# A transformer layer on eight cores: row statistics taken ahead of the normalization, more weight chunks quantized in the projections, output sums evicted by ScalarE, an even weave of feed-forward matmuls

**Profiler page.** The page is one execution under the profiler, slowest core; times in us unless marked ns, Lnnn a source line. Parts: engine busy times, 40 slices in busy tenths (PEclk is TensorE's granted clock), DMA queues, the critical chain, the costliest instruction groups (busy, mean ns, idle before and its releaser), DMA issues.

```text
span 4576.9 us, 71771 instructions; the slowest of 8 cores (4534.1 to 4576.9 us)
## 1 busy us (share of the span) xinstructions
PE 4239.4 (93%) x25984; PEld 2524.2 (55%) x25984; DVE 2298.6 (50%) x3278; ACT 1745.7 (38%) x1856; POOL 461.2 (10%) x526
## 2 busy tenths in 40 slices
PE   6897987799799999999999978799999999999998
PEld 3343433344345666666666634366666666666665
DVE  4266875677642677777777547554004400440040
ACT  3311122321115899999999810130023003300300
POOL 1131432113130000000000000000100010001010
PEclk9898998989899999999999989899999999999999
DMA  9458653675653455555554588856655665566554
GB/s 239 122 149 219 159 154 100 172 189 131 174 130 108 120 131 189 162 171 166 168 170 159 150 230 235 228 170 197 206 151 151 201 211 145 170 179 195 162 192 147
DMA packets 260499, 778.73 MB, mean 170 GB/s; under 512 B 65232, under 2 KB 126240, under 8 KB 214848
## 3 DMA queue, kind: packets, MB, share of 16 engines
q1 hardware_dynamic: 166640, 580.71, 41.4%
q0 software_dynamic: 31504, 117.66, 12.7%
q10 hardware_dynamic: 62016, 75.77, 5.1%
HBM read 641.97 MB, written 174.06 MB: 178 GB/s over the span
## 4 chain that ended last, share of the span: by engine, by line
PE 74%; DMA 9%; DVE 8%; issue 4%; SPq 3%; ACT 2%; POOL 0%; DVEq 0%; ACTq 0%; POOLq 0%
PE psum L919 18%; PE psum L903 15%; PE psum L774 12%; PE psum L826 10%; PE psum L800 9%; PE psum L771 6%; PE psum L814 3%; DMA acc_h<-acs_d 2%; DMA qin<-w1h 2%; SPq L654 2%; DMA xn_h<-xnb 1%; DVE bst L1127 1%; DVE qam L1150 1%; DVE an L1334 1%; DVE qin L1165 1%
## 5 line engine op out<-in xcount | busy, mean ns | idle before, releaser
L1028 ACT ACTIVATE pt<-psum,cneg 128x1024 bf16<-128x1024 f32 x1024 | 1088.3, 1114 | 95.9 <-PE psum L800 93.1
L919 PE MATMUL psum<-g,w2t 128*128 128x512 bf16 x4096 | 892.4, 381 | 13.3 <-DMA w2t<-w2q 10.9
L919 PEld LDWEIGHTS psum<-g,w2t 128*128 128x128 bf16 x4096 | 589.5, 144 | 315.9 <-issue 23.7
L903 PE MATMUL psum<-xlt_b,w1t 128*128 128x512 bf16 x2048 | 442.7, 379 | 0.0
L1074 ACT ACTIVATE g<-psum,b_s 128x512 bf16<-128x512 f32 x210 | 144.1, 687 | 634.3 <-PE psum L903 486.8
L903 PEld LDWEIGHTS psum<-xlt_b,w1t 128*128 128x128 bf16 x2048 | 295.2, 144 | 146.8
L774 PE MATMUL psum<-xnt,w_a 128*128 128x512 bf16 x1536 | 354.9, 393 | 19.4 <-DVE t L1235 19.4
L1090 ACT ACTIVATE h<-psum,b_s 128x512 bf16<-128x512 f32 x64 | 44.0, 687 | 857.1 <-PE psum L919 857.1
L826 PEld LDWEIGHTS psum<-vh_b,pt 128*128 128x128 bf16 x4096 | 273.9, 98 | 136.4 <-issue 37.4
L826 PEld LDWEIGHTS psum<-vh_a,pt 128*128 128x128 bf16 x4096 | 273.2, 97 | 132.5 <-issue 31.3
L826 PE MATMUL psum<-vh_b,pt 128*128 128x129 bf16 x4096 | 318.2, 220 | 19.8 <-DVE an L1334 17.6
(11 more groups left out here) (156 smaller groups left out, 4579.4 us busy)
## 6 DMA issues: line engine op xcount, KB each, us to landing
w2t<-w2q SPq DMA_DIRECT2D x128, 1024.0 KB, 5.5
w1t<-w1q SPq DMA_DIRECT2D x210, 512.0 KB, 4.0
qin<-w1h SPq DMA_DIRECT2D x64, 1024.0 KB, 10.2
qin<-w2h SPq DMA_DIRECT2D x50, 1024.0 KB, 7.6
w1q<-qout SPq DMA_DIRECT2D x64, 512.0 KB
w2q<-qout SPq DMA_DIRECT2D x24, 1024.0 KB
v_h<-stage ACTq DMA_DIRECT2D x32, 520.0 KB, 10.5
k_t<-stage ACTq DMA_DIRECT2D x32, 512.0 KB, 6.7
```

Of the source, the lines that this page charges most:

```text
L903: mm = t.matmul(bk(RING[n % 8]), w1t[:, c6 % 6, :, kt], xlt[tb % 2][:, kt, :], start=(kt == 0), stop=(kt == KT - 1))
L919: mm = t.matmul(bk(RING[n % 8]), w2t[:, m % 4, :, k], gsl[GSLOT[(tb, a)]][:, k, :], start=(a == 0 and k == 0), stop=(a == 1 and k == 31))
L1028: sc.activation(pt[:, gp % 6, :], psum[:, 2 * (gp % 2):2 * (gp % 2) + 2, :].rearrange("p a b -> p (a b)"), AF.Exp, bias=cneg[:, h:h + 1], ...
```

**Old kernel.**

| | before |
|---|---|
| time, 2 runs | 4658.71 and 5106.13 us (median 4882.42) |
| time of the profiled execution | 4578.57 us |
| its span, slowest core (all cores) | 4576.9 us (4534.1 to 4576.9) |
| granted TensorE clock, mean per core | 0.963 to 0.970 |
| PE busy | 4239.4 us (93%) |
| DVE, ACT busy | 2298.6 us (50%), 1745.7 us (38%) |
| DMA, mean | 170 GB/s |
| PE on the chain that ended last | 74% |

**Task.**

```python
xn = layernorm(x)                                   # x: [4, 4096, 2048] f32
q, k, v = xn @ Wq.T + bq, xn @ Wk.T + bk, xn @ Wv.T + bv     # 16 heads of 128
q, k = rope(q), rope(k)
attn = softmax(q @ k.T / sqrt(128)) @ v
a = attn @ Wo.T + bo
def mx_linear(x, W, b):                             # blocks of 32 along the contraction
    return bf16_round(mx_quant(x) @ mx_quant(W).T + b)   # shared exponent, 8 bits
h = mx_linear(mx_layernorm(xn, ln_w, ln_b), W1, b1)      # 2048 -> 8192
h = mx_linear(mx_gelu(h), W2, b2)                        # 8192 -> 2048
out = x + a + bf16_round(bf16_round(xn) + h)
```

**Patch.**

- "X" is split: "L" (VectorE's statistics) is placed one or more events ahead of "X" (ScalarE's normalization).
- `pieces()` plans the chunks of stage A with the time of their DMAs as well; 60 chunks are quantized there in place of 52, and 4 in place of 12 in stage C.
- Fill: 2, 1 x 14, 0 matmuls per step, inside one group of attention; its bank alternates between 6 and 7 with that of the transposed outputs; its weights are loaded earlier in SyncE's order.
- `normalize` divides bank by bank, and TensorE waits for each bank apart; the transposition of the last group's output is one step later.
- Stage C: ScalarE evicts the sums with the bias and stores them; the residual (`xtl`) is loaded by GpSimd's queue in the epilogue of stage F and added there by VectorE.
- The feed-forward input of the first 512 tokens is used where stage B has it (`xla`) and not loaded again; `w1t` has 5 buffers in place of 6; the sum is added in place in four `acl` buffers.

```diff
@@ pe_order
-        put(e0 - 2, ("X", tiles[0], 0))
+        put(e0 - 3, ("L", tiles[0], 0))
+        put(e0 - 2, ("L", tiles[1], 0), ("X", tiles[0], 0))
...
-                    put(e0 + k * step, ("X", i + 2, 0))
+                    put(e0 + k * step, ("L", i + 2, 0))
+                    put(e0 + (k + 1) * step, ("X", i + 2, 0))
...
-QA = 52
+QA = 60
...
-            while k < 3 * QA and td + PIECE_US[k % 3] <= tp + 3.46 + margin:
-                found.setdefault(n, []).append((k // 3, k % 3))
-                td += PIECE_US[k % 3]
+            while k < 3 * QA:
+                c, part = k // 3, k % 3
+                if part == 0:
+                    start = max(td, done.get((c - 2, 2), 0.0) + 10.5)
+                elif part == 2 and c % 2 == 0:
+                    start = max(td, done.get((c - 1, 2), 0.0) + 9.5)
+                else:
+                    start = td
+                if start > max(td, tp) + 0.5 or start + PIECE_US[part] > tp + 3.46 + margin:
+                    break
...
-FILLS = [3, 2, 1, 1, 1, 1, 1, 1, 0, 0, 0, 0, 1, 1, 1, 2]
+FILLS = [2] + [1] * 14 + [0]
...
-NC_, ND_ = 12, (0, 2, 2)
+NC_, ND_ = 4, (0, 2, 2)
@@ tensor, attention
-                    if i == 0 and gq >= 1:
-                        t.wait_ge(sem("v_an"), gq)
...
+                    for half in range(2):
+                        if i == 0 and gq >= 1:
+                            t.wait_ge(sem("v_an"), 2 * gq - 1 + half)
+                        for k in range(2):
+                            kc = 2 * i + k
+                            for j in (2 * half, 2 * half + 1):
...
-                    if i == 2 and gq >= 1:
+                    if i == 3 and gq >= 1:
                         back(gq - 1)
@@ scalar, stage C
-                sc.wait_ge(sem("v_c"), n + 1)
-                sc.dma_start(acc_h[wu * 4 + e4, :, tb * 512:(tb + 1) * 512],
-                             acs[n % 4][:]).then_inc(sem(f"ac_st{n % 4}"), 16)
+                sc.activation(acs[:, n % 4, :], bk(n % 6), AF.Identity, bias=boe[:, et:et + 1]).then_inc(sem("s_c"), 1)
+                if n >= 1:
+                    store_sum(n - 1)
@@ vector, stage C
-                v.scalar_tensor_tensor(acs[n % 4][:], bk(n % 6), boe[:, et:et + 1], xtt[:, n % 4, :],
-                                       ALU.add, ALU.add).then_inc(sem("v_c"), 1)
@@ vector, epilogue of stage F
+                mark(v.tensor_tensor(acl[:, r % 4, :], acl[:, r % 4, :], xtl[:, r % 2, :], ALU.add))
...
-                v.tensor_tensor(ob[:, r % 2, :], h2[:, r % 2, :], acl[:, r % 2, :], ALU.add).then_inc(sem("v_out"), 1)
+                v.tensor_tensor(acl[:, r % 4, :], h2[:, r % 2, :], acl[:, r % 4, :], ALU.add).then_inc(sem("v_out"), 1)
@@ sync, from stage C on
-            for n in range(4):
-                load_xt(n)
...
-            load_xlt(0)
...
-            for n in range(4, 64):
-                load_xt(n)
...
             sy.wait_ge(sem("t_c"), 64)
...
-            load_w1(NF + 4)
             load_w1(NF + 5)
+            load_w1(NF + 6)
             load_xlt(1)
```

More of the change, by code:

```diff
@@ L83, in pe_order @@
     put_group(range(28, 32), 4 * first_of[11] + 12, 1, (1,))
+    for i in range(4):
+        yield ("L", i, 0)
     yield ("X", 0, 0)
@@ L112, in pieces @@
     found, tp, td, k = {}, 0.0, 0.0, 0
+    done = {}
     for n, (what, i, _) in enumerate(ORDER):
@@ L116, in pieces @@
             if UNITS[PERIODS[i // 4][0]][0] != "V":
-                td = max(td, tp) + 1.6
+                td = max(td, tp + 0.7) + 1.6
         elif what == "T":
             tp += 0.5
-        elif what == "X":
+        elif what == "L":
             td += 4.9
-        else:
+        elif what == "N":
             tp += 0.5
@@ L125, in pieces @@
         td = max(td, tp - 10.0)
-        if what == "E" and i >= 4 * ULAST[2] + 3:
-            while k < 3 * QA and td + PIECE_US[k % 3] <= tp + 3.46 + margin:
-                found.setdefault(n, []).append((k // 3, k % 3))
-                td += PIECE_US[k % 3]
+        if what == "E" and i >= 4 * ULAST[2] + 5:
+            while k < 3 * QA:
[8 more added lines that the diff above has]
+                    break
+                found.setdefault(n, []).append((c, part))
+                td = start + PIECE_US[part]
+                done[c, part] = td
                 k += 1
@@ L137 @@
 NF = 46
-FILL0 = 17
-FILLS = [3, 2, 1, 1, 1, 1, 1, 1, 0, 0, 0, 0, 1, 1, 1, 2]
+FILL0 = 64 - NF
+FILLS = [2] + [1] * 14 + [0]
 def fill_steps():
-    steps, done = {}, 0
+    steps = {}
     for f in range(NF):
-        left = [(16 * (FILL0 + f) + i, FILLS[i]) for i in range(12, 16)]
-        left += [(16 * (FILL0 + f + 1) + i, FILLS[i]) for i in range(8)]
         kt = 0
-        for gv, n in left:
-            steps[gv] = [(f, kt + x) for x in range(n)]
+        for i, n in enumerate(FILLS):
+            steps[16 * (FILL0 + f) + i] = [(f, kt + x) for x in range(n)]
             kt += n
@@ L324, in build @@
     qout2 = at("qout2", [128, 4096], BF16, 152)
[L325 to L331, removed]
+    acs = at("acs", [128, 4, 512], F32, 160)
+    gsl = [at(f"g_{i}", [128, 32, 512], BF16, kb) for i, kb in enumerate((0, 32, 80))]
+    xlt = [xla, at("xlt_b", [128, KT, 512], BF16, 168)]
+    w1t = at("w1t", [128, 5, 128, KT], BF16, 112)
+    xtl = at("xtl", [128, 2, 512], F32, 132)
     w2t = at("w2t", [128, 4, 128, 32], BF16, 136)
@@ L334, in build @@
     xft = at("xft", [128, 2, 512], BF16, 188)
[L335 to L338, removed]
+    h2 = at("h2", [128, 2, 512], BF16, 190)
+    acl = at("acl", [128, 4, 512], F32, 192)
+    gtms = [at("gtm_a", [128, 2, 8, 128], BF16, 168), at("gtm_b", [128, 2, 8, 128], BF16, 200)]
     psum = nc.alloc_psum_tensor("psum", [128, 8, 512], F32)
@@ L346, in build, with at_sums, fill_bank @@
     av_sums = psum[:, 4:6, 0:2 * VW].rearrange("p b (j c) -> p b j c", c=VW)
-    at_sums = psum[:, 6, :].bitcast(BF16)[:, 0:512]
+    def at_sums(gq):
+        return psum[:, 6 + gq % 2, :].bitcast(BF16)[:, 0:512]
+    def fill_bank(f):
+        return bk(6 + (FILL0 + f) % 2)
     def tp_half(n):
@@ L468, in load_wo @@
                 for k4 in range(4):
+                    if wu == 1 and k4 == 3:
+                        g.wait_ge(sem("t_f"), NF)
                     g.dma_start(wos[wu % 2][:, 4 * k4:4 * k4 + 4, :],
@@ L511, in _ @@
                     g.dma_start(xft[:, r % 2, :], xnT_h[et, :, tok]).then_inc(sem(f"xf_ld{r % 2}"), 16)
-                    g.dma_start(acl[:, r % 2, :], acc_h[et, :, tok]).then_inc(sem(f"ac_ld{r % 2}"), 16)
+                    g.dma_start(xtl[:, r % 2, :], xT[et, :, tok]).then_inc(sem(f"xt_ld{r % 2}"), 16)
+                    if r >= 4:
+                        g.wait_ge(sem(f"o_st{r % 4}"), 16 * (r // 4))
+                    g.dma_start(acl[:, r % 4, :], acc_h[et, :, tok]).then_inc(sem(f"ac_ld{r % 4}"), 16)
                 if r >= 1:
@@ L516, in _ @@
                     g.dma_start(outT[q % 16, :, (q // 16) * 512:(q // 16 + 1) * 512],
-                                ob[:, q % 2, :]).then_inc(sem(f"o_st{q % 2}"), 16)
-            for p in range(2):
-                g.wait_ge(sem(f"o_st{p}"), 16 * 32)
+                                acl[:, q % 4, :]).then_inc(sem(f"o_st{q % 4}"), 16)
+            for p in range(4):
+                g.wait_ge(sem(f"o_st{p}"), 16 * 16)
         @blk.sync
@@ L614, in load_w1f, with store_h1 @@
                 sy.dma_start(w1f[f % 2][:].rearrange("p a b -> p (a b)"), w1q[f]).then_inc(sem(f"wf_ld{f % 2}"), 16)
+            def store_h1(f):
+                sy.wait_ge(sem("v_fe"), f + 1)
+                sy.dma_start(h1_h[f], h1s[:]).then_inc(sem("h1_st"), 16)
             load_p(0)
@@ L619, in _ @@
             for gq in range(64):
+                if 0 <= gq - FILL0 + 1 < NF:
+                    load_w1f(gq - FILL0 + 1)
                 if gq % 4 == 0 and 4 <= gq and gq // 4 + 1 < H:
@@ L629, in _ @@
                     c += 1
[L630 to L636, removed]
+                if gq > FILL0:
+                    store_h1(gq - FILL0 - 1)
                 for m, part in PARTS[gq]:
@@ L643, in _ @@
             assert c == QB
+            store_h1(NF - 1)
             def load_xlt(tb):
                 if tb == 1:
-                    sy.wait_ge(sem("v_c"), 64)
+                    sy.wait_ge(sem("xlq_st"), 16 * 16)
+                    sy.wait_ge(sem("v_gq"), 4)
+                    sy.wait_ge(sem("s_c"), 64)
                     for k in range(4):
                         sy.wait_ge(sem(f"ac_st{k}"), 16 * 16)
-                if tb >= 2:
-                    sy.wait_ge(sem("t_f"), 64 * (tb - 1))
+                if tb == 2:
+                    sy.wait_ge(sem("t_f"), 64)
+                    sy.wait_ge(sem("xla_ld"), 256)
+                if tb == 3:
+                    sy.wait_ge(sem("t_f"), 128)
                 for kt in range(KT):
@@ L661, in load_w1 @@
                 k = f - NF
[L662 to L671, removed]
+                if k >= 5:
+                    sy.wait_ge(sem("t_f"), f - 4)
```

(89 more changed lines are left out.)

55 lines of the change are left out of this document (22 added, 33 removed).

**Effect.** The edit saved 3.9% of the run time.

The changed kernel is faster: the ratio of its runs to those of the kernel before is 0.9609, 95% interval 0.9592 to 0.9627. All times here leave out runs in a slower state of the chip, which came with both kernels and which the medians over all runs (4575.28 and 4704.72 us) mix in.

The account below looks back on a forecast made before the run. TensorE was taken to bound stages A, C and F, and in attention TensorE and ScalarE were both near their limit. Sum: 4578 - 60 - 20 - 45 - 10 = 4443 us; 8 times in 10 between 4370 and 4545.

Parts of the forecast that it names:

- Stage A, taken at 60 us: K, Q, V projections with layer normalization: shorter TensorE waits behind ScalarE and VectorE, less the cost of more chunks; 60 us off.
- Two waits of TensorE: Stage A: tile copies and squares (62.5 and 58.3 us) behind ScalarE; two long stops (43.1 us) behind VectorE's rope products.
- A third to a half of these waits: Stage A: statistics placed ahead should remove this share of TensorE's waits for tile copies (62.5 us) and squares (58.3 us).
- something for eight more chunks on VectorE: Stage A: an unsized cost set against the gains, as VectorE bounds the stage locally though not on average.
- Attention, taken at 20 us: Attention: an even weave of fill matmuls and division bank by bank shorten waits for scores and division; 20 us off.
- The output projection, taken at 45 us: Stage C: the 31 us stop goes, and residual loads and eight chunks leave the stage; 45 us off.
- the step that named the cause: Stage C: TensorE bounds it; the 31 us stop comes from residual loads behind sixteen transposing loads in SyncE's queue.
- Behind the projection, taken at 10 us: 2900 to 2950 us: TensorE idled 31 us for W1 tiles; one more loaded ahead, but five buffers for six; 10 us off.
- The order was said to stay: After the projection: W1 tiles stay behind the next transposing loads, with one more tile loaded ahead.
- the 16 MB of residual loads, forecast at nothing: Stage F: these loads and one more VectorE addition per output tile are off the path, with 64 matmuls per tile; 0 us.
- The rival: Stage A: eight more chunks delay rope products, five or more 20 us stops, about 4530 us; within 2% was given 0.26.

**Why the prediction was right, and where it was not.**

Forecast were 4443 us and a kernel faster by about 3%; measured were some 4385 us, a ratio of 0.9609, 0.9592 to 0.9627. The direction and the range, 4370 to 4545 us, held, the time near its lower end. The gain was taken too small, and the term that was mis-sized is stage A, the K, Q, V projections with the layer normalization. The sum also started from 4578 us, an execution some 15 us above most others of the kernel before; its slowest core had a stretch of low clock (see below).

**The main cause.** The K, Q, V projections with the layer normalization end 107.6 us earlier (median of eight cores, 1419.4 to 1311.8 us). Two edits do it, about half each. With the statistics put back beside the normalization alone, the stage ended 49 us later (1360.9 us); with the old plan of the quantization chunks alone, 60 us later (1371.9 us); with both undone and eight chunks moved back to the output projection, 106 us later, at 1417.8 us. TensorE waits less there, and its matmuls run at a higher clock.

**Stage A, taken at 60 us.** Two waits of TensorE were to shrink, and both did.

The first was behind ScalarE, which runs in order: it stands at a normalization until VectorE's statistics come, with the squares and the copies of transposed tiles behind it. A third to a half of these waits was to go, and half did: 120.8 to 61.5 us. But it was not spread as forecast. The wait for squares fell from 58.3 to 11.9 us; that for the tiles went from 62.5 to 49.6, all of it in the first 200 us, where another wait took its place. And ScalarE still stands at most normalizations: 129.4 us for the statistics, where it was 160.9, and 161.3 with only the two steps put together again. So the edit did not do away with ScalarE's wait; what it did away with is most of TensorE's wait for the squares behind it.

The second was behind VectorE, which stood at chunks whose data had not landed, with the rope products behind it, which TensorE needs to get its banks back. This wait fell from 43.1 to 5.5 us. Most of it is the time of the DMAs: with only the distances of 10.5 and 9.5 us that the plan keeps between chunks taken out, it asks for chunks faster than their loads land, 39 of the 60 us came back, and TensorE's wait rose to 35.9 us. Here too the engine's own wait stayed: VectorE waited 89 us for the chunks' loads and stores before, and 97 us after, with eight chunks more. The plan has less work behind these waits that TensorE needs; this reading is an inference from the waits, not a run of its own.

What failed is the size of the step, in two ways.
- It took the rows' waits as the whole price. On the slowest cores TensorE's idle time fell by 69 us, but the same 6020 matmuls also took 40 us less, 1240.5 to 1200.8 us; the mean granted clock of the stage was 0.92 of full speed and is 0.96. Waits bring the clock to the lower of its levels, 1.2 GHz, and the matmuls behind them are slow for a time. Between 600 and 900 us, where the waits are many and short, core 5 was busy at the lower level for 44 us before and 26 us after the change (by the trace's records of the granted clock); with the two steps put together again it was 44. The long stop between 400 and 500 us cost little of this kind: the clock was at the lower level for 31 us of it, and TensorE was busy in 5 of them. The page "TensorE: Matmul & The Clock Gate" of the Trainium skill, section "HAM oscillation — how this bites in real kernels", says that repeated waits bring the clock down and that the matmuls behind them pay again; by that rule a wait costs more than its own length. The trace agrees between 600 and 900 us, and hardly shows it at the one long stop.
- It set aside something for eight more chunks on VectorE. They cost the stage nothing that shows: with 52 chunks under the new plan it ended at 1314.6 us, with 60 at 1311.8 us (medians).

Most of the 40 us is no gain of the change. On two cores of the kernel before, one of them the slowest, the clock from 900 to 1100 us was 0.83 while TensorE was busy 96% of the time; the other six had 0.94 to 0.96, and in the seven profiled runs afterwards every core had 0.94 or more there. At 0.81 for 160 us this stretch alone lengthened the matmuls by some 30 us, an estimate from these two numbers. A core without it tells what the change did: on core 5 the matmuls took 19 us less (1219.5 to 1200.8), as TensorE was busy at the lower level for 94 us before and 57 us after, and the idle time fell by 74 us. So the waits alone were more than the 60 us, and the clock added some 19.

**Attention, taken at 20 us.** It measured 20.3 us on the slowest cores and 13.6 by the medians; the exponentials' wait for scores fell from 93.1 to 57.9 us and TensorE's for the division from 33.5 to 23.6 us. Which of the even weave, the order of weight loads and the division by banks gave how much was not tried.

**The output projection, taken at 45 us.** It measured 50.0 us, and 45.4 by the medians, and TensorE has no stop left in it. But the step that named the cause failed. It said that TensorE bounds the stage, and that its stop of 31 us came from the residual's loads standing behind sixteen transposing loads in SyncE's queue. They do stand there, but with that order alone changed in the kernel before, its time did not move (ratio 0.9991, 0.9969 to 1.0013): one stop of 31.5 us became many, 40.4 us in all, with the DMA engines 97% busy or more in the worst 100 us. The record speaks for the sum of the stage's transfers, though no run takes transfers alone out of it. Its chain of waits ran through transfers before, 46% through stores of sums alone, and is 97% matmuls after; the stage ran at 231 GB/s and a DMA share of 0.84, and then at 164 GB/s and 0.57. The page "DMA: Bandwidth & Descriptors" of the Trainium skill, section "Issuing engines are not separate DMA queues", says that transfers of all issuing engines end on the same 16 DMA engines and interleave there. The traces agree: a store of a sum on ScalarE's queue took 9.5 to 11.6 us in the median to land, and takes 3.9 since the residual's loads on SyncE's queue and eight chunks' on GpSimd's have left the stage.

Three things left VectorE or the stage: the residual's loads, the evictions and eight chunks. They were not tried apart in the kernel before, so how the 50 us divide stays open. In the changed kernel, 12 chunks in place of 4 cost 22.6 us (250.0 in place of 227.4), but by a stop that the kernel before did not have: six chunks in a row made the bias sums late, ScalarE waited up to 33.1 us for them, and TensorE 21.2 us for ScalarE.

**Behind the projection, taken at 10 us.** It measured 19.6 us. The wait for W1 tiles behind the transposing loads was 32.4 us and is 9.5: 23 less. The order was said to stay, and it does; but the transposing loads begin 10 us behind the last projection matmul (2717.2 to 2726.9 us) where it was 16 us (2896.1 to 2912.6 us), one more tile is asked for ahead of them, and issuing the sixteen of them takes 20.2 us where it was 34.3. The DMA share around them was 0.92 (2900 to 2950 us) and is 0.57 (2700 to 2750 us). So 14 of the 23 us go with faster transposing loads at DMA engines that are less full. The wait for W2 tiles rose from 10.9 to 19.5 us; what raised it was not tried, so the 16 MB of residual loads, forecast at nothing together with the additional VectorE operation, are not cleared of these 9 us. Nothing else of theirs shows.

**The rival**, eight more chunks that bring five or more stops of 20 us, did not come: under the new plan one stop of 5.5 us was left.

**What to carry to other kernels.**

When engines run in order, a short operation of one engine that another waits for should stand one or more places ahead of the waiting one: statistics moved one or more sums ahead of each normalization were worth 49 us here. It need not end the wait of the engine in between, as long as the engine that bounds the stage no longer stands behind it. Filler work needs a plan that knows when its data lands as well as what it costs the engine; with that, 60 chunks fit where 52 had brought stops of 20 us. Before a stop is put down to the order of one queue, follow the chain of waits over the whole stage: the DMA share at the stop itself was 0.73 here and gave no warning, but the chain ran through transfers for most of the stage, and there another order only moved the stop.

**What the runs showed of the hardware.**

Short waits close together cost more of the clock than one long stop. In the stretch of 400 to 500 us the kernel before, with a stop of 19.4 us and another of 8.8, did 357 matmuls in 73.8 busy us and the changed one 456 in 93.9: a matmul took as long in both (0.21 us), although the mean clock was 0.85 and 0.97, since the clock was low while TensorE idled. Between 600 and 900 us the kernel with statistics and normalization together idled 70 us, in waits of up to 11.2 us, at a clock of 0.86 to 0.91; there TensorE of core 5 was busy at the lower level, 1.2 GHz, for 44 us, where it was 26 us in the changed kernel.

The clock of a core can also be low without idle time to account for it. On the two odd cores of the kernel before the granted clock stood at 0.81 in every stretch of 20 us from 940 to 1080 us, which is neither of the levels 1.2 and 2.4 GHz, while TensorE did not idle; over 900 to 1100 us both idled less (8 and 9 us) than the other six (14 to 21). Each matmul of 512 columns took 437 ns there and 379 a little later, so that 64 projection matmuls took 16.91 us and then 13.92. Cores 0 and 1 of the same die had 0.96 and 0.95. What lowered the clock stays open. From the slowest core's chain of waits (start us, us, what):

```profile
1012.20 16.91 PE psum L774 x64
...
1097.19 13.92 PE psum L774 x64
```
